# Attention stage: scores, rotation, row statistics and routing redistributed over the engines, with the routed rows transposed second in TensorE's iteration

## The edit

The causal mask is put into PSUM by four bf16 products with the identity, and the scores are accumulated on it; VectorE takes the maxima from PSUM and subtracts them while it copies. The two parts of the rotated queries are added by accumulating products on TensorE in place of an addition on VectorE; keys are rotated as before and doubled by two additions. The router transposes the rows before their normalisation, second in the iteration and into bank 5 (that of the queries' products), and the row's factor is applied to the logits. The residual addition to `x` and the layer norm's shift move from GpSimd to VectorE. One addition replaces three small GpSimd operations. The routing weights are computed once for all 64 tiles after the pipeline, in place of once per two groups. The copy of the slot numbers waits for the scatters that used the buffer last, and the scatters wait for `flat`.

```diff
-        fT_ps = ps[:, 3, :].rearrange("p (t f) -> p t f", f=P)
+        fT_ps = ps[:, 5, :].rearrange("p (t f) -> p t f", f=P)
-        rank_ps = ps[:, 5, 384:384 + TB * NE].rearrange("p (t e) -> p t e", e=NE)
+        rank_ps = ps[:, 3, 384:384 + TB * NE].rearrange("p (t e) -> p t e", e=NE)
...
# VectorE
+                for k in range(2):
+                    need(eng, scattered[2 * par + k], 32 * (g - 2 * par - 1))
                 eng.tensor_copy(slot[:, par], c.place[:, :, tiles]).then_inc(s.slot_ok, 2)
...
-                    eng.tensor_copy(lg[:, (1 - b) * GT:(1 - b) * GT + GT, :], lg_ps).then_inc(s.lg_ok, 1)
+                    eng.wait_ge(s.r3_ok, 2 * g + 2)
+                    eng.tensor_tensor(lg[:, tile4(g), :], lg_ps, r3[:, tile4(g)].unsqueeze(2).broadcast_to([P, GT, NE]), ALU.mult)\
+                       .then_inc(s.lg_ok, 1)
...
-                    eng.tensor_tensor(s_sb[:, b].rearrange("p t h n -> p h t n"), s_ps, causal, ALU.add).then_inc(s.centred, 1)
+                    eng.tensor_reduce(mx[:], s_ps, AX, ALU.max).then_inc(s.centred, 1)
...
-                    eng.tensor_reduce(mx[:], s_sb[:, b], AX, ALU.max).then_inc(s.centred, 1)
...
-                    eng.tensor_tensor(s_sb[:, b], s_sb[:, b], mx[:].unsqueeze(3)
-                                      .broadcast_to([P, GT, H, N]), ALU.subtract).then_inc(s.centred, 1)
+                    eng.tensor_tensor(s_sb[:, b].rearrange("p t h n -> p h t n"), s_ps, mx[:].unsqueeze(3)
+                                      .broadcast_to([P, H, GT, N]), ALU.subtract).then_inc(s.centred, 1)
...
+                    eng.scalar_tensor_tensor(shift[:, b], mv[:, b, :, 0], -1.0, rr[:, b, GT:2 * GT], ALU.mult, ALU.mult)\
+                       .then_inc(s.shift_ok, 1)
...
-                    eng.tensor_tensor(qk[:, 1 - b, :, 0:H], t4[:, :, 0:H], h4[:, :, 0:H], ALU.add)
-                    for k in range(KV):
...
+                    for a in range(2):
+                        m = eng.tensor_tensor(kk[:, :, :, a], k1, k2, ALU.add)
...
                     eng.tensor_tensor(fq, at_ps, fq, ALU.add).then_inc(s.x1_ok, 1)
+                    eng.wait_ge(s.x1_ok, g + 1)
+                    eng.tensor_tensor(c.x[:, tile4(g), :], c.x[:, tile4(g), :], fq, ALU.add).then_inc(s.x_ok, 1)
             pipeline(eng, body, LAG, unroll=U, lead=U - 1)
             work_out(eng)
+            weights()
...
# GpSimd
-                    eng.tensor_scalar(minus[:, b], mv[:, b, :, 0], -1.0, None, ALU.mult)
-                    eng.tensor_scalar(var[:, b, 0:GT], mv[:, b, :, 1], 1.0, EPS, ALU.mult, ALU.add)
-                    eng.tensor_scalar(var[:, b, GT:2 * GT], mv[:, b, :, 1], 1.0 + EPS_RMS, EPS_RMS * EPS, ALU.mult, ALU.add)\
-                       .then_inc(s.rr_ok, 1)
+                    eng.tensor_tensor(var[:, b].rearrange("p (k t) -> p k t", k=2), mv[:, b, :, 1].unsqueeze(1).broadcast_to([P, 2, GT]),
+                                      eps[:], ALU.add).then_inc(s.rr_ok, 1)
...
-                    eng.tensor_tensor(shift[:, b], minus[:, b], rr[:, b, GT:2 * GT], ALU.mult).then_inc(s.rr_ok, 1)
...
+                        eng.wait_ge(s.flat_ok, g + half)
...
-                    eng.tensor_tensor(c.x[:, tile4(g), :], c.x[:, tile4(g), :], fq, ALU.add).then_inc(s.x_ok, 1)
...
# TensorE
+                    for hd in range(H):
+                        eng.matmul(s_ps[:, hd], ident16[:], causal16[:].unsqueeze(1).broadcast_to([P, GT, N]),
+                                   start=True, stop=False, skip_group_check=True)
...
+                g = i - 4
+                if live(g):
+                    eng.wait_ge(s.x1_ok, g + 1)
+                    need(eng, s.lg_ok, g)
...
+                    for t in range(GT):
+                        m = eng.transpose(fT_ps[:, t, :], f[:, q, t, :], c.ident[:])
+                    m.then_inc(s.fT_done, 1)
...
                     eng.wait_ge(s.hT_ok, g + 1)
-                    need(eng, s.lg_ok, g - 3)
+                    need(eng, s.fT_ok, g - 2)
                     for t in range(GT):
                         m = eng.matmul(qk_ps[:, t // 2, t % 2 * 6:t % 2 * 6 + 6, :], hT[:, 1 - b, t, :], c.wqk[:],
...
+                        for k, (part, stop) in enumerate(((turn, False), (half, True))):
+                            t6 = part[:].rearrange("p (t a) d -> p t a d", t=GT)[:, t]
+                            eng.matmul(qT_ps[:, t * P:t * P + P], t6[:, 0:H].rearrange("p a d -> p (a d)"), c.ident[:],
+                                       start=(k == 0), stop=stop)
...
-                    eng.wait_ge(s.flat_ok, g + 1)
-                    for t in range(GT):
-                        m = eng.transpose(fT_ps[:, t, :], flat[:, q // 2, b * GT + t, :], c.ident[:])
-                    m.then_inc(s.fT_done, 1)
```

More of the change, by code:

```diff
@@ L479, in attention @@
         rr = sb("rr", [P, 2, 2 * GT])
-        minus = sb("minus", [P, 2, GT])
         shift = sb("shift", [P, 2, GT])
+        eps = sb("eps", [P, 2, GT]); ln1 = sb("ln1", [P, 1])
         h = sb("h", [P, 2, GT, D])
@@ L484, in attention @@
         hT = sb("hT", [P, 2, GT, P])
-        qk = sb("qk", [P, 2, GT, 2 * H, HD])
+        kk = sb("kk", [P, GT, KV, 2, HD])
         turn = sb("turn", [P, GT * 6, HD])
@@ L491, in attention @@
         s_sb = sb("s_sb", [P, 2, GT, H, N])
-        mx = sb("mx", [P, GT, H])
+        mx = sb("mx", [P, H, GT])
         pT = sb("pT", [P, 2, GT, KV, P])
@@ L499, in attention @@
         var3 = sb("var3", [P, 2, GT])
-        r3 = sb("r3", [P, 2, GT])
+        r3 = sb("r3", [P, T])
         flat = far("flat", [P, 2, TB, D])
         fT = far("fT", [P, 2, GT, P])
-        lg = sb("lg", [P, TB, NE])
-        m1 = sb("m1", [P, TB]); m2 = sb("m2", [P, TB]); km = sb("km", [P, TB])
+        lg = far("lg", [P, T, NE])
+        m1 = far("m1", [P, T]); m2 = far("m2", [P, T]); km = sb("km", [P, TB])
         ra = sb("ra", [P, TB, NE]); rb = sb("rb", [P, TB, NE])
-        ex = sb("ex", [P, TB, NE + 1])
+        ex = far("ex", [P, T, NE + 1])
         rank = sb("rank", [P, TB, NE])
         m16 = sb("m16", [P, TB, NE], BF16)
-        zsum = sb("zsum", [P, TB]); wa = sb("wa", [P, TB]); wb = sb("wb", [P, TB])
+        zsum = far("zsum", [P, T]); wa = far("wa", [P, T])
         slot = sb("slot", [P, 2, 2, TB], I32)
+        ident16 = sb("ident16", [P, P], BF16)
+        causal16 = sb("causal16", [P, N], BF16)
         ps = ctx.enter_context(nc.psum_tensor("b_ps", [P, 8, 512], F32))
@@ L530, in attention @@
         s.stats = sem("stats")
-        s.centred, s.turned1, s.turned, s.recip = sem("centred"), sem("turned1"), sem("turned"), sem("recip")
+        s.centred, s.turned, s.shift_ok, s.recip = sem("centred"), sem("turned"), sem("shift_ok"), sem("recip")
         s.y_ok, s.h_ok, s.x1_ok, s.x_ok = sem("y_ok"), sem("h_ok"), sem("x1_ok"), sem("x_ok")
@@ L538, in attention @@
         s.e_ok, s.pT_ok, s.yT_ok, s.ssq_ok = sem("e_ok"), sem("pT_ok"), sem("yT_ok"), sem("ssq_ok")
+        s.wchain = sem("wchain")
         s.fT_ok, s.rank_in, s.ex_in, s.ex_ok = sem("fT_ok"), sem("rank_in"), sem("ex_in"), sem("ex_ok")
@@ L541, in attention @@
         scattered = c.scattered_in
-        STEPS, FIRST_STEPS = 25, 12
+        STEPS, FIRST_STEPS = 19, 12
         def as_table(buffer, pattern, a, b):
@@ L570, in vector @@
             eng.tensor_copy(c.low16[:], c.tab[:, T_LOW:T_LOW + P]).then_inc(s.ready, 1)
+            eng.tensor_copy(ident16[:], c.ident[:]).then_inc(s.ready, 1)
+            eng.memset(eps[:, 0], EPS).then_inc(s.ready, 1)
+            eng.memset(eps[:, 1], EPS_RMS * EPS / (1.0 + EPS_RMS)).then_inc(s.ready, 1)
+            eng.wait_ge(c.later_in, c.later_count)
+            eng.tensor_scalar(ln1[:], c.ln1, float((1.0 + EPS_RMS) ** -0.5), None, ALU.mult).then_inc(s.ready, 1)
+            eng.tensor_copy(causal16[:], c.tab[:, T_CAUSAL:T_CAUSAL + N]).then_inc(s.ready, 1)
             def route(g, part, between, par=None):
@@ L591, in route @@
                 if part == 0:
-                    choose(g, step, o1, o2, rev, wide)
+                    choose(g, step, o1, o2, tiles, rev, wide)
                     assert count[0] == FIRST_STEPS
@@ L596, in route, with choose @@
                     assert count[0] == STEPS
-            def choose(g, step, o1, o2, rev, wide):
-                step(eng.tensor_reduce(m1[:], lg[:], AX, ALU.max))
-                step(eng.tensor_tensor(ra[:], lg[:], wide(m1[:]), ALU.is_equal))
+            def choose(g, step, o1, o2, tiles, rev, wide):
+                step(eng.tensor_reduce(m1[:, tiles], lg[:, tiles, :], AX, ALU.max))
+                step(eng.tensor_tensor(ra[:], lg[:, tiles, :], wide(m1[:, tiles]), ALU.is_equal))
                 step(eng.tensor_tensor(ra[:], ra[:], rev, ALU.mult))
@@ L604, in choose @@
                 step(eng.tensor_tensor(o1, ra[:], wide(km[:]), ALU.is_equal))
-                step(eng.scalar_tensor_tensor(rb[:], o1, NEG, lg[:], ALU.mult, ALU.add))
-                step(eng.tensor_reduce(m2[:], rb[:], AX, ALU.max))
```

(143 more changed lines are left out.)

6 lines of the change are left out of this document (1 added, 5 removed).

## What the kernel has to compute

```python
x = x + L0_gnn(layernorm(x), adj, ...)
x = x + L0_ffn(layernorm(x), ...)          # the stage that is changed
x = x + L1_gnn(layernorm(x), nodemask, adj, W)
x = x + L1_ffn(layernorm(x), ...)

def L0_ffn(x):                             # 4 heads of 32, 2 key/value heads
    h = rmsnorm(x, ln1_w)
    q, k, v = heads(h @ wq.T), heads(h @ wk.T), heads(h @ wv.T)
    q, k = (a * cos + rotate_half(a) * sin for a in (q, k))
    scores = where(causal, q @ k.T / sqrt(32), -1e30)
    x = x + (softmax(scores) @ v) @ wo.T
    flat = rmsnorm(x, ln2_w)
    probs = softmax(flat @ router_w.T)
    tp, ti = top_k(probs, 2);  tp = tp / (sum(tp) + 1e-9)
    out = sum over the 2 chosen e of tp[e] * ((silu(flat @ w1[e].T) * (flat @ w3[e].T)) @ w2[e].T)
    return x + out
```

## The kernel as it stood

| | us |
|---|---|
| median of 3 runs | 1096.67 (1093.77 to 1098.89) |
| the profiled execution: its time | 1098.85 |
| the profiled execution: span of the trace | 1096.7 |
| busy in 300 to 340 us of the span: PE / DVE / ACT / POOL | 27.11 / 31.97 / 23.37 / 30.82 of 40 |
| busy in 420 to 460 us: PE / DVE / ACT / POOL | 3.52 / 16.56 / 1.98 / 23.99 of 40 |

### One profiled run, no edit

How to read it: one execution, slowest core, us unless ns; L and a number is a source line. 1 busy time by engine, 2 the same in 40 slices (tenths; PEclk the granted TensorE clock), 3 DMA queues, 4 the chain that set the end, 5 groups by cost and what they waited for, 6 DMA issues and landing times.

```text
span 1096.7 us, 27016 instructions
## 1 busy us (share of the span) xinstructions
PE 844.6 (77%) x8097; PEld 705.8 (64%) x8098; DVE 716.6 (65%) x2337; ACT 585.1 (53%) x1463; POOL 519.4 (47%) x709
## 2 busy tenths in 40 slices
PE   1989477676676750399999999996158999899987
PEld 1868466566565640399999999996034655556564
DVE  2676577887778737166666666664357888778753
ACT  2566457556465530256565665654137667565753
POOL 3456424488778787482121110001766666656210
PEclk9998689898889855599999999998569999999999
DMA  9600000011010112142222222221111121111100
GB/s 232 180 3 1 2 1 2 7 36 33 28 31 27 40 42 67 58 123 77 61 77 61 58 60 59 60 60 41 43 35 42 42 55 50 39 48 39 30 20 20
DMA packets 75296, 54.52 MB, mean 50 GB/s; under 512 B 20034, under 2 KB 68366, under 8 KB 75086
## 3 DMA queue, kind: packets, MB, share of 16 engines
q1 hardware_dynamic: 62429, 29.63, 10.1%
q0 software_dynamic: 9904, 19.71, 6.4%
q10 hardware_dynamic: 2880, 4.19, 1.4%
HBM read 31.47 MB, written 22.02 MB: 49 GB/s over the span
## 4 chain that ended last, share of the span: by engine, by line
PE 53%; DVE 19%; issue 10%; POOL 9%; ACT 5%; DMA 2%; SPq 1%; DVEq 1%; ACTq 0%; POOLq 0%
PE d_ps L1141 17%; PE d_ps L1149 8%; PE e_ps L1599 5%; POOL rows L788 4%; PE e_ps L1674 3%; PE e_ps L1603 3%; PE e_ps L1672 2%; PE d_ps L1132 2%; PE b_ps L957 1%; DVE b_mx L680 1%; DVE e_st L1421 1%; DVE b_turn L696 1%; DVE b_s_sb L676 1%; POOL e_got L1312 1%; PE e_ps L1630 1%
## 5 line engine op out<-in xcount | busy, mean ns | idle before, releaser
L1141 PE MATMUL d_ps<-d_rT,d_ws 128*128 128x128 f32 x1632 | 207.4, 277 | 0.1
L1312 POOL DMA_INDIRECT e_got<-picked,e_at x128 | 124.9, 976 | 155.3 <-SPq L1118 98.2
L1141 PEld LDWEIGHTS d_ps<-d_rT,d_ws 128*128 128x128 f32 x1632 | 194.7, 194 | 2.5 <-DVE d_hid L1204 1.5
L1200 DVE SCALAR_TENSOR_TENSOR d_u<-d_th,d_ps 128x384 f32<-128x384 f32 x136 | 75.4, 554 | 110.8 <-ACT d_th L1179 110.8
L788 POOL DMA_INDIRECT rows<-b_flat,b_slot x128 | 127.6, 997 | 38.6 <-issue 38.6
L1149 PE MATMUL d_ps<-w,d_hid 128*128 x816 | 113.5, 275 | 0.5 <-DVE d_hid L1204 0.5
L1149 PEld LDWEIGHTS d_ps<-w,d_hid 128*128 128x128 f32 x816 | 102.1, 192 | 0.7 <-issue 0.7
L1166 ACT ACTIVATE d_y<-d_ps 128x128 f32<-128x128 f32 x136 | 37.8, 278 | 114.6 <-PE d_ps L1149 114.6
L1523 ACT ACTIVATE e_z<-x,e_shift,e_rstd 128x128 f32 (+1 forms) x128 | 52.7, 482 | 79.2 <-POOL e_shift L1306 79.1
L1204 DVE SCALAR_TENSOR_TENSOR d_hid<-d_u,d_ps 128x384 f32<-128x384 f32 x136 | 75.3, 554 | 6.4 <-PE d_ps L1141 0.3
L1171 ACT ACTIVATE d_rT<-d_ps,cols 128x128 f32<-128x128 f32 x136 | 49.4, 363 | 44.1 <-PE d_ps L1132 44.1
(11 more groups left out here) (289 smaller groups left out, 2092.3 us busy)
## 6 DMA issues: line engine op xcount, KB each, us to landing
d_rows<-rows SPq DMA_DIRECT2D x136, 64.0 KB, 1.8
picked<-d_y SPq DMA_DIRECT2D x136, 64.0 KB, 1.6
out<-x SPq DMA_DIRECT2D x16, 256.0 KB, 2.4
w<-in_w SPq DMA_DIRECT2D x1, 2728.0 KB
rows<-b_flat,b_slot POOLq DMA_INDIRECT x128, 2.2
masked<-in_nodemask POOLq DMA_DIRECT2D x16, 128.0 KB, 3.4
e_got<-picked,e_at POOLq DMA_INDIRECT x128, 2.6
adj<-in_adj SPq DMA_DIRECT2D x8, 128.0 KB, 10.1
```

Source lines behind the costliest of these rows:

```text
L1141: m = eng.matmul(out[:, cols], ws[:, b, k, cols], rT[:, b], start=True, stop=True)
L1200: eng.scalar_tensor_tensor(u[:, b], th[:, b], 1.0, a_ps[b], ALU.add, ALU.mult).then_inc(s.u_ok, 1)
L1312: eng.indirect_dma_start(got[:, q, k, t, :], None, c.dram["picked"], bass.IndirectOffsetOnAxis(ap=at[:, q, k, t:t + 1], axis=0)).then_inc( ...
```

## A guess before measuring

The prediction took GpSimd to bound the attention stage from first to last scatter, VectorE before; 26 us plus 10 us saved made 36, less a few us for a slower loop, giving 1062 us, range 1046 to 1080.

## On the chip

Change in run time: -1.6%.

The kernel after took 1079.22 us (median of 4, 1077.86 to 1082.13), the kernel before 1097.15 us beside it: a ratio of 0.9844, 95% interval 0.9811 to 0.9876. It is faster by 18 us; 35 were forecast.

The account below looks back on a forecast made before the run.

Parts of the forecast that it names:

- up to the first scatter: Before the first scatter VectorE sets the pace; lighter by about 1.5 us an iteration over some seven iterations, 10 us.
- the forecast's 1.5 us an iteration: VectorE before the first scatter: loses mask pass, part of rotation and weights' small operations, gains residual addition at 0.7 us.
- all on the path as long as GpSimd stays saturated: After the first scatter, GpSimd spared twelve residual additions and about eight groups' statistics: 12 x 1.26 + 8 x 1.42 = 26 us.
- 36 in the sum: Whole attention stage: 26 us spared on GpSimd after the first scatter plus 10 us from VectorE before it.
- the loop at 14 to 15 us: Loop iteration may settle there, as TensorE gets extra products, perhaps 1.5 us, and early transposes hold the queries' products.
- GpSimd's 13.8 us: In the loop after the change: GpSimd's figure of 13.8 us, above which the loop may settle, costing a few us.
- what was called free: After the pipeline: the weights lie beside the last scatters and should cost nothing; later stages don't change.
- The feared way: Early transposes wait for VectorE's last addition, serialise TensorE behind VectorE, add 1 us to each of 16 iterations: 1113 us.

## Looking back

### Why the prediction was right in direction and half too large

**The main cause.** The gain comes from VectorE, not from GpSimd. Each iteration of the pipeline is a ring: VectorE adds the attention's result, takes statistics and routes, works through the scores and the rotation; TensorE transposes queries and keys; ScalarE copies them out; TensorE multiplies with the output weights; VectorE adds again. The change takes three things out of VectorE's share of it: the mask's pass (1.20 us), the sum of the two query parts (0.69 us), and the routing weights in every second iteration. With these three put back, and GpSimd's work too, the kernel took 1099.36 us, 1.0046 of the kernel before; with GpSimd's work alone put back it took 1081.55 us, 0.9862. The three together are thus worth 0.0184 of the time, 20 us, which is as much as the whole gain. In the trace it shows as TensorE's wait for VectorE's last rotation step: 33.2 us between 160 and 340 us before, none after. It shows as well in the chain of waits over eight iterations of the loop: 69 of its 140 us were VectorE's work before, 29 of 134 after, while TensorE's rose from 30 to 54 and ScalarE's from 10 to 27. After the change these two make up most of the chain.

**Right: up to the first scatter.** It was forecast that VectorE sets the pace there and that a lighter VectorE brings about 10 us. The first scatter came at 204.42 instead of 215.33 us, 10.9 earlier; 1.1 of these were there already when the first iteration began its reciprocal root. With GpSimd's work put back the gain up to there was still 6.6 us, and with VectorE's work put back as well it was gone. In the trace before, VectorE's stretch from its addition of the attention's result to the end of the rotated keys took 274.42 to 283.60 = 9.2 us in an iteration without routing; after, from 265.69 to the end of the rotated halves at 273.34, with which TensorE can begin, it took 7.7. These are the forecast's 1.5 us an iteration, in part by luck: its sum held the weights, which this iteration does not have.

**Wrong: "all on the path as long as GpSimd stays saturated".** It was forecast that from the first scatter on GpSimd sets the pace, so that the 26 us of work it is spared, of 36 in the sum, come off the time. GpSimd hardly waited in the kernel before, and that was taken to mean that it set the loop. It did not: with half of its scatters taken out of the loop, 5 us per iteration, eight iterations took 140.1 us against 140.0. GpSimd's work was nearly as long as the ring: it waited 5 of those 140 us, which leaves about 17 us of work in an iteration of 17.5. With GpSimd's relief alone, the kernel took 1101.21 us, 1.0046 of before: the addition of 0.69 us and the shift of 0.16 that went to VectorE lay on the ring and lengthened the eight iterations from 140.0 to 146.5 us. In the change as a whole the relief makes no difference that these runs settle (0.9844 with it, 0.9862 without, intervals that overlap): it spares GpSimd and loads the ring.

The trace before held the sign of this: the chain of waits went through VectorE, TensorE and ScalarE up to about 380 us, and through GpSimd only from there, where the pipeline drains and 48 scatters are left (start us, us, what):

```profile
379.16 1.08 ACT b_junk L881 x7
380.70 1.04 POOL b_r L798
381.74 2.08 POOL x L800
383.98 1.06 POOL rows L788
```

Only that last part is GpSimd's. From GpSimd's reciprocal root of iteration 15 to the last scatter the time fell by 3.7 us to 93.6, but in the kernel with GpSimd's old work it was 93.6 us as well, so even there the relief is not shown to be the cause.

**Wrong in size: the loop at 14 to 15 us.** It was said that an iteration may settle there rather than at GpSimd's 13.8 us. It settled at 133.9 / 8 = 16.7. The kernel with GpSimd's old work ran at 16.2, with GpSimd now truly the limit, so that the ring without the residual addition is at most that long. The two loops differ by 4.1 us, and one pause of TensorE of 3.5 us, which lies on the chain of waits of the kernel after (shown at the end), would account for most of it. The ring had not been summed before the forecast; the waits of the others were read as GpSimd's doing.

**Right: what was called free.** The weights after the pipeline ended at 415.05 us, the last scatter began at 430.08. The part after the last scatter is 648.0 us against 646.7.

**The feared way.** The early transposes were to put TensorE behind VectorE and cost 1 us an iteration. The new order with all of the old work took 1.0046 of the kernel before, 0.3 us per iteration (5 us / 16): the new order has a cost, but a small one, and no run shows whether it is that of the early transposes.

**Not settled.** How the gain divides among the three parts. Put back alone in the kernel after, the mask cost 0.0049 of the time, the queries 0.0024 and the weights 0.0014, the last two within the uncertainty; queries and weights together cost 0.0100. That more than one path of the ring is nearly as long as the longest would fit this, but the intervals are too wide to show it, and no run shows which path it is in each case. Nor how much of the 20 us is VectorE's time itself: TensorE's granted clock from 160 to 340 us was 0.80 of full speed with the three parts put back and 0.92 without them, and before the first scatter (119 to 205 us) it rose from 0.82 in the kernel before to 0.93 in the kernel after. These are means of stretches in which it stood at both of its levels, 1.2 and 2.4 GHz. Faster products may be part of the gain, and no run separates them from VectorE's shorter work.

### What to carry to other kernels

An engine without idle time need not set the pace: in a pipeline with buffers between the engines its work can happen to match a ring of the others, so before counting its relief as gain, look whether the chain of waits passes through it, or take half of its work out and see whether the period moves. Work that is moved from a full engine to one on the ring is paid there, here 0.8 us per iteration for an addition of 0.69 and a small operation of 0.16. Parts taken back singly told too little here, three costs of 1.5 to 5.4 us, each with an interval about as wide; take back all, then pairs.

### What the runs showed of the hardware

A small GpSimd operation took five times as long while VectorE subtracted from on-chip memory to on-chip memory. Timeline of VectorE and GpSimd in the kernel before:

```profile
244.84 1.57 DVE L684 TENSOR_TENSOR b_s_sb<-b_s_sb,b_mx 128x1024 f32<-128x1024 f32 x1
245.30 1.20 POOL L768 TENSOR_SCALAR b_minus<-b_mv 128x4 f32<-128x4 f32 x1
246.56 0.19 POOL L769 TENSOR_SCALAR b_var<-b_mv 128x4 f32<-128x4 f32 x1
```

The operation on 128x4 values took 1.20 us and ended with VectorE's; the like one after it took 0.19. Beside a subtraction that reads the scores from PSUM, the same operation took 0.23 us. From the kernel with GpSimd's old work:

```profile
221.20 1.22 DVE L697 TENSOR_TENSOR b_s_sb<-b_ps,b_mx 128x1024 f32<-128x1024 f32 x1
221.43 0.23 POOL L780 TENSOR_SCALAR b_minus<-b_mv 128x4 f32<-128x4 f32 x1
```

Its mean from 200 to 340 us was 712 ns before and 227 ns there:

```profile
L768 POOL TENSOR_SCALAR b_minus<-b_mv 128x4 f32<-128x4 f32 x8 | 5.7, 712 | 1.4 <-DVE b_mv L670 1.4
```

```profile
L780 POOL TENSOR_SCALAR b_minus<-b_mv 128x4 f32<-128x4 f32 x9 | 2.0, 227 | 0.0
```

The Trainium skill, "SBUF — State Buffer", section "Who interferes with whom", states that a VectorE instruction with two inputs in on-chip memory contends with a GpSimd instruction that reads it, and that one with at most one such input, outside the two-port modes, does not. The trace agrees, with 1.20 against 0.23 us.

The issue of an indirect DMA was lengthened too. At 367.92 us of the kernel before one took 1.84 us beside a subtraction of 1.67, against 0.96 for most others; in the kernel after and the one with GpSimd's old work, whose subtraction reads PSUM, none between 200 and 400 us took over 1.3.

At iteration 12, where the program's loop of four iterations begins anew, TensorE stood still for 3.5 us in the profiled execution of the kernel after, and its rows ran slower afterwards. Timeline of TensorE after:

```profile
283.46 1.01 PE L915 MATMUL b_ps<-b_causal,b_ident 128*128 128x256 bf16 x4 [3.54 <-issue]
...
290.44 2.28 PE L957 MATMUL b_ps<-wqk,b_hT 128*128 128x192 f32 x8
...
304.63 1.57 PE L957 MATMUL b_ps<-wqk,b_hT 128*128 128x192 f32 x8
```

The products with the query and key weights took 2.28 us there and 1.57 one iteration later. The granted clock was 0.57 of full speed from 286 to 293 us, near the lower of its two levels (1.2 GHz), and 1.00 from 300 to 307, the upper one (2.4 GHz). In the kernel before it was VectorE that paused at the same place, for 2.35 us. The pause was not part of the forecast's sum, and no run here isolates it.
